# Attention stage of an eight-core adaLN block: queries copied into group order by ScalarE, with masks, waits, row sums and a weight load at other places

**Trace summary.** One profiled execution on the slowest core, in us unless ns is written; L12 is line 12 of the kernel. 1 busy time (PEld: TensorE's weight loads), 2 busy tenths in 40 slices (PEclk: granted clock), 3 DMA queues, 4 the chain that ended last, 5 costly groups with the idle time before them and its releaser, 6 DMA issues.

```text
span 3001.9 us, 50776 instructions; the slowest of 8 cores (2985.3 to 3001.9 us)
## 1 busy us (share of the span) xinstructions
PE 2878.3 (96%) x17114; PEld 1609.7 (54%) x17114; DVE 1841.1 (61%) x3112; ACT 1029.3 (34%) x1886; POOL 160.6 (5%) x292
## 2 busy tenths in 40 slices
PE   5799999898999998989999999999999999999999
PEld 2466555555567765766676444444444444444444
DVE  3588777865565666656765655565555555555653
ACT  1566555454233332333233222222222222222221
POOL 1011111110000000000000000000000000000000
PEclk8899999999999999999999999999999999999999
DMA  9977877486766656656676622222222212222122
GB/s 227 153 181 177 168 167 171 122 151 182 243 187 199 202 185 191 210 183 203 205 217 209 189 61 64 57 51 56 60 64 59 55 50 60 64 64 53 47 53 53
DMA packets 503559, 397.05 MB, mean 132 GB/s; under 512 B 352516, under 2 KB 397700, under 8 KB 502024
## 3 DMA queue, kind: packets, MB, share of 16 engines
q1 hardware_dynamic: 493320, 368.63, 44.8%
q0 software_dynamic: 9984, 25.17, 6.2%
HBM read 280.70 MB, written 83.90 MB: 121 GB/s over the span
## 4 chain that ended last, share of the span: by engine, by line
PE 66%; DMA 14%; DVE 8%; SPq 5%; issue 4%; ACT 1%; DVEq 0%; POOL 0%; ACTq 0%; POOLq 0%
PE P L1039 15%; PE P L1018 15%; PE P L1025 14%; PE P L941 7%; PE P L857 6%; DMA prep<-gT 3%; PE P L887 3%; SPq L449 3%; DMA prep<-uT 2%; DMA prep<-dT 2%; PE P L839 2%; DVE psums L1403 2%; PE P L898 1%; DMA scr_x<-hb 1%; PE P L799 1%
## 5 line engine op out<-in xcount | busy, mean ns | idle before, releaser
L1018 PE MATMUL P<-Gw,xqT 128*128 128x512 fp8e4 x2048 | 483.8, 379 | 4.4 <-ACT sg L1777 4.0
L1025 PE MATMUL P<-Uw,xqT 128*128 128x512 fp8e4 x2048 | 483.8, 379 | 0.0
L1777 ACT ACTIVATE sg<-P,gs 128x512 f32<-128x512 f32 x256 | 175.6, 687 | 815.2 <-PE P L1018 725.8
L941 PE MATMUL P<-PJ,hid 128*128 128x512 bf16 x2048 | 452.1, 380 | 1.3 <-ACT hid L1744 1.3
L1039 PE MATMUL P<-Dw,pT 128*128 128x512 fp8e4 x2048 | 447.1, 379 | 0.0
L1744 ACT ACTIVATE hid<-P,fcb_s 128x256 bf16<-128x256 f32 x512 | 214.7, 471 | 443.0 <-PE P L857 431.4
L1560 DVE TENSOR_TENSOR pbuf<-sg,P 128x512 f32<-128x512 f32 x256 | 175.3, 685 | 285.0 <-PE P L1025 274.5
L1018 PEld LDWEIGHTS P<-Gw,xqT 128*128 128x128 bf16 x2048 | 200.1, 98 | 246.9 <-issue 6.1
L1025 PEld LDWEIGHTS P<-Uw,xqT 128*128 128x128 bf16 x2048 | 200.4, 98 | 241.6
L1039 PEld LDWEIGHTS P<-Dw,pT 128*128 128x128 bf16 x2048 | 200.4, 98 | 241.6
L941 PEld LDWEIGHTS P<-PJ,hid 128*128 128x128 bf16 x2048 | 199.8, 98 | 236.3 <-issue 6.8
(11 more groups left out here) (122 smaller groups left out, 3040.0 us busy)
## 6 DMA issues: line engine op xcount, KB each, us to landing
prep<-gT SPq DMA_DIRECT2D x128, 256.0 KB, 3.6
prep<-uT SPq DMA_DIRECT2D x128, 256.0 KB, 3.6
prep<-dT SPq DMA_DIRECT2D x128, 256.0 KB, 3.6
xr<-x SPq DMA_DIRECT2D x32, 512.0 KB, 6.0
scr_x<-hb SPq DMA_DIRECT2D x32, 512.0 KB, 3.8
x2r<-scr_x SPq DMA_DIRECT2D x32, 512.0 KB, 7.3
xp<-x SPq DMA_DIRECT2D x32, 512.0 KB, 7.2
scr_x<-xp SPq DMA_DIRECT2D x32, 512.0 KB, 4.4
```

What stands on the lines that cost most here:

```text
L941: mm = t.matmul(out=bank[:], lhsT=hid[:, (kc + 16) % 32, 128 * j:128 * (j + 1)], rhs=PJ[:, kc, 512 * n:512 * (n + 1)], start=(kc == first) ...
L1018: mm = t.matmul(out=GB[n % 2][:], lhsT=xqT[i % 2][:, kc, :], rhs=Gw[:, kc, 512 * n:512 * (n + 1)], start=(kc == 0), stop=(kc == KC - 1))
L1025: mm = t.matmul(out=UB[n % 2][:], lhsT=xqT[i % 2][:, kc, :], rhs=Uw[:, kc, 512 * n:512 * (n + 1)], start=(kc == 0), stop=(kc == KC - 1))
L1777: a.activation(out=sg[k % 2][:], in_=(P[0], P[1])[n % 2][:], func=AF.Silu, scale=gs[i % 2][:]).then_inc(f_sg, 1)
```

**Timings so far.**

| what | value |
|---|---|
| time before, median of 3 (range) | 3020.67 us (3000.81 to 3311.43) |
| the profiled execution | 3003.44 us, span of its slowest core 3001.9 us |
| granted TensorE clock, cores 0 to 7 | 0.983 to 0.986 |
| TensorE busy, 153 to 700 us (attention) | 517.96 of 547 us |
| VectorE busy, 153 to 700 us | 428.49 of 547 us |
| ScalarE busy, 153 to 700 us | 317.54 of 547 us |
| TensorE busy, 0 to 153 us | 102.3 of 153 us |
| TensorE busy, 700 to 760 us | 48.54 of 60 us |
| TensorE busy, 760 to 1930 us (first MLP) | 1141.69 of 1170 us |
| TensorE busy, 1930 to 3002 us (second MLP) | 1067.83 of 1072 us |

**Task.**

```python
h  = layernorm(x) * (1 + ca) + sa                  # six rows of modulation from silu(c) @ wmod
xn = layernorm(h) * ln1_w + ln1_b
q, k, v = xn @ q_w.T, xn @ k_w.T, xn @ v_w.T       # each split into 16 heads of 64
q = elu(q) + 1 ; k = elu(k) + 1
kv    = einsum('bhnd,bhne->bnde', k, v)            # over the HEADS, for each token
qkv   = einsum('bhnd,bnde->bhne', q, kv)
qk    = einsum('bhnd,bnd->bhn', q, k.sum(axis=1))
h     = h + (qkv / qk[..., None]) @ o_w.T
h     = h + gelu(layernorm(h) @ fc_w.T) @ proj_w.T # first MLP, 4096 wide
x     = x + ga * h
x     = x + gb * ternary_ffn(layernorm(x) * (1 + cb) + sb)   # second MLP, int8-like acts
```

**Change tried.** ScalarE copies `Qd` into a new tile `Qp` in which the 128 (token, head) columns of a group lie side by side, in two halves per chunk (`q_groups`), and `attn_S` reads `Qp`. `Qp` lies at the place of `Qst`, so VectorE's writes to `Qst` wait for `attn_S` of the chunk before, and the DMAs into `Qd` wait for the copies. VectorE's `masks(a0)` stands ahead of the second tile's centering, and other steps of the norm stand later. In chunk 0 ScalarE writes both `xn` tiles ahead of the queries' eviction, and TensorE transposes one slot earlier. `Wo` is loaded after the first `Qd`; the cast pieces begin one chunk later. In the first MLP the wait for a store of chunk 13 stands at use 8 and not 0, and in the two chunks with `mod` steps 4 of these, and not 16, stand ahead of the norm's bias.

```diff
+    Qp = at("Qp", 72, [128, H * 128], BF16)
...
         elif c in MODC:
-            cut = [0, 16, max(16, n // 2)]
+            cut = [0, 4, 16]
...
                     s.wait_ge(kq_out, 8 * c + 8)
+                    if c > 0:
+                        s.wait_ge(qp_out, 2 * c)
                     head_split(Qd, Qst, qd_in)
...
+                    if c == 1:
+                        g.wait_ge(qd_in, 64)
+                        w_load(Wo, "oT", wo_in)
                     for j in range(2):
                         i = 2 * (c + 1) + j
                         rstd(ln_ag2, i + 1, mv2[j], va_out, 2 * (2 * (c + 1)) + 2 + j + 1, va[j],
...
-                    if c == 0:
-                        g.wait_ge(wq_in, 16)
-                        w_load(Wo, "oT", wo_in)
...
-                if 0 <= c < NX - 4:
+                if 1 <= c < NX - 3:
                     for _ in range(per):
                         cast_piece()
...
                 if st == 0:
                     t.wait_ge(kd_in, 64 * (c + 1))
-                    t.wait_ge(qd_in, 64 * (c + 1))
+                if st % 2 == 0:
+                    t.wait_ge(qp_out, 2 * c + st // 2 + 1)
...
                                       lhsT=Kd[64 * th:64 * th + 64, g::16],
-                                      rhs=Qd[64 * th:64 * th + 64, g::16],
+                                      rhs=Qp[64 * th:64 * th + 64, 128 * g:128 * g + 128],
...
-                    if c == 0 and back in (-3, -1):
-                        tr_x(1, (back + 3) // 2)
+                    if c == 0 and back in (-4, -2):
+                        tr_x(1, (back + 4) // 2)
...
-                if c > 0 and k == 4:
-                    v.wait_ge(qd_in, 64 * c)
+                if c > 0 and k in (4, 6):
+                    v.wait_ge(at_SB, 4 * (c - 1) + k - 2)
...
                 if nxt:
-                    ln_center(i1)
                     ln_scale(i0)
                 elu(c, 2)
                 if att:
                     masks(a0)
                 if nxt:
-                    ln_scale(i1)
+                    ln_center(i1)
                 if o2:
                     o_evac(c - 2, 0)
+                v_evac(c, 1)
                 if nxt:
                     ln_stats2(i0)
-                v_evac(c, 1)
-                if nxt:
-                    ln_stats2(i1)
+                    ln_scale(i1)
                 if att:
                     masks(a0 + 1)
                     quotient(a0)
+                if nxt:
+                    ln_stats2(i1)
                 elu(c, 3)
...
+            def q_groups(c, h):
+
+                a.wait_ge(qd_in, 64 * (c + 1))
+                a.activation(out=Qp[:, 1024 * h:1024 * (h + 1)].rearrange("p (g m) -> p g m", g=8),
+                             in_=Qd[:, :].rearrange("p (m g) -> p g m", g=16)[
+                                 :, 8 * h:8 * h + 8, :], func=AF.Identity).then_inc(qp_out, 1)
+
...
                 exp_relu(c, 0)
+                if c > 0:
+                    q_groups(c - 1, 0)
                 exp_relu(c, 1)
+                if c > 0:
+                    q_groups(c - 1, 1)
                 exp_relu(c, 2)
...
-                exp_relu(c, 4)
+                if c > 0:
+                    exp_relu(c, 4)
                 for j in range(2):
                     if c + 1 < NX:
                         xn_tile(2 * (c + 1) + j)
                     else:
                         xn2_tile(j)
-                    if j == 0:
+                    if j == 0 and c > 0:
                         exp_relu(c, 5)
+                if c == 0:
+                    exp_relu(c, 4)
+                    evac4(c + 1, 0)
+                    exp_relu(c, 5)
...
+                    if c == 0 and u in (1, 3):
+                        q_groups(NX - 1, u // 2)
                     a.wait_ge(fc_mm, 32 * c + 2 * u + 2)
-                    if c == 0 and u == 0:
+                    if c == 0 and u == 8:
                         for j in range(2):
                             a.wait_ge(*x2_stored(NX - 3, j))
```

More of the change, by code:

```diff
@@ L207, in build_nc @@
     kq_mm = sem("kq_mm"); kq_act = sem("kq_act"); kq_out = sem("kq_out")
-    kd_in = sem("kd_in"); qd_in = sem("qd_in")
+    kd_in = sem("kd_in"); qd_in = sem("qd_in"); qp_out = sem("qp_out")
     at_ln = sem("at_ln"); at_SA = sem("at_SA"); at_SB = sem("at_SB"); at_mask = sem("at_mask")
@@ L1718, in _ @@
                         xn2_tile(j)
-                    if j == 0:
+                    if j == 0 and c > 0:
                         exp_relu(c, 5)
+                if c == 0:
+                    exp_relu(c, 4)
+                    evac4(c + 1, 0)
+                    exp_relu(c, 5)
                 if c > 0:
                     recip(a0 + 2)
-                evac4(c + 1, 0)
+                if c > 0:
+                    evac4(c + 1, 0)
                 exp_relu(c, 6)
+                if c == 0:
+                    evac4(c + 1, 1)
                 exp_relu(c, 7)
-                evac4(c + 1, 1)
+                if c > 0:
+                    evac4(c + 1, 1)
                 if c > 0:
```

**After the run.** The edit saved 1.0% of the run time.

The changed kernel takes 2978.38 us (median of 4, 2976.3 to 2979.75); in the same comparison the kernel before takes 3016.57 us (median of 4, 3000.81 to 3311.43). The ratio is 0.9898, 95% interval [0.9875, 0.9921]: faster by 1.0%, about 31 us. Forecast were 2947 us. Executions over 1.5% longer than the fastest of their kernel, 3311.43 us among them, are left out of every ratio here; that leaves one experiment with two executions and no interval, and of the trace of the ungrouped copies, where one die ran at a lower granted clock, only the four cores of the other die are read.

What follows compares the result with a forecast made beforehand. The prediction took TensorE to set the time where the change acts; 26 + 9 + 6 + 10 = 51 us off the 3003 us profiled, and a few more as later gaps shrink, gave 2947 us, range 2915 to 2985.

Steps and rivals of the forecast that it cites:

- A score step saves 0.4 us, 26 us in all: Attention score matmuls: contiguous rows save a little over half of 43 us, 0.4 us a step, 26 us.
- The copies cost 1.3 us each, and off the path: 30 copies in the attention stage and two behind it, 1.3 us each, 40 us of ScalarE, off the path.
- Masks ahead of norms get nothing of their own: VectorE's masks placed ahead of norms: no gain of their own in the sum.
- The start gains 12 us, less 3 for the weight load: Start: xn before the queries' eviction and Wo held back gain 12 us, less 3 for Wo arriving later.
- The wait at the first MLP shrinks from 8.7 to about 3 us, 6 us: First MLP: 8.7 us of waiting shrinks to some 3, as the next output product still needs its DMA; 6 us.
- The 9.6 us gap ahead of the norm's bias closes, 10 us: With 4 modulation steps ahead of the bias, the 9.6 us gap closes; 10 us with its slow start.
- The rival: Copies wait for Qd, hold back evictions, starve TensorE of banks: 5 us in 15 chunks, 75 us, 3027 us; slower 0.04.

Runs made afterwards that it cites:

- ungrouped copies: The changed kernel with ScalarE's copies reading Qd in order, without the grouping, so scores pair other heads and tokens; ratio to the kernel before 0.9857 [0.9819, 0.9896].

**Why the prediction was wrong in size and right in direction.**

The kernel became faster by 1.0%, ratio 0.9898 [0.9875, 0.9921], about 31 us against the 51 us and more that were forecast. The main cause of what it gained is a step that was given nothing: VectorE masks the scores ahead of the second tile's centering. With that order of masks and norms alone the ratio is 0.9911 [0.9883, 0.994], about 27 us, and a steady attention chunk (the mean of ten) falls from 38.4 to 36.4 us. The copies of the queries, forecast as the largest gain, are worth nothing in sum: with all of the change but the copies the ratio is 0.9887 [0.9858, 0.9916]. So the right direction is in part luck: the largest term of the sum brought nothing, and a term put at nothing brought most of what was gained. Below, TensorE's lead is how much sooner than before it begins the same transposes.

- **"A score step saves 0.4 us, 26 us in all": right in direction, too small.** A step went from 1.08 to 0.40 us, 0.68 us at 64 places, 43.5 us of TensorE's time; busy time of the score matmuls fell from 73.7 to 30.4 us. The forecast counted only a little over half of this, as the weights are still read one element in sixteen; but these set no limit: a weight load took 146 ns (median) before and after, and a step of eight matmuls took 0.40 us all the same, 50 ns a matmul like those on contiguous rows (25.5 us over 512). That reading one element in sixteen is slow agrees with the Trainium skill, "SBUF — State Buffer", section "Door 1: The DMA port swizzle", which says that full bandwidth needs at least two accesses to the same 16-byte line and that a line for each access costs a penalty; here elements of two bytes lie 32 bytes apart, and a matmul took 144 ns and not 59 (30.4 us over 512).
- **"The copies cost 1.3 us each, and off the path": the step that failed.** A copy takes 2.09 us, as it reads one element in sixteen as well; a copy of as many elements in order takes 1.07 us. (The 1.3 us, given without a row, is near what writing `xn`, 128x1024 elements read in order, takes before: 1263 ns.) And it is on the path. ScalarE's utilisation (218.74 of 367 us before) says that there is room, not where. That `Qd` lands before the copies was nearly right: over ten steady chunks they waited 1.9 us for it. But the second copy of a chunk stood ahead of the third eviction of keys; VectorE's masks stand behind the join of that eviction; and what VectorE does for the next chunk's `xn` stands behind the masks. With each copy made twice a steady chunk grew by 4.4 us for 4.2 us added. With the second copy one place later, at the same cost, the chunk fell from 36.9 to 35.5 us. VectorE's joins of the keys (`Kst`) show the wait, 173 to 540 us (busy us, mean ns | idle before, releaser), after the change and with the copy one place later:

```profile
L1201 DVE SCALAR_TENSOR_TENSOR Kst<-Eb,Rb 128x512 bf16<-128x512 bf16 x40 | 27.5, 688 | 24.9 <-ACT Rb L1699 24.9
```

```profile
L1201 DVE SCALAR_TENSOR_TENSOR Kst<-Eb,Rb 128x512 bf16<-128x512 bf16 x40 | 27.5, 686 | 9.3 <-ACT Rb L1699 9.3
```

  The Trainium skill, "TensorE: Matmul & The Clock Gate", in its table of specifications, gives ScalarE and VectorE strictly first-in, first-out queues; the traces agree, since no eviction passed a copy that stood ahead of it: the third began at 409.31 us in a chunk whose copy ran from 407.35 to 409.43.
- **"Masks ahead of norms get nothing of their own": wrong, and the largest miss on the other side.** Before, the second tile's centering waited for a store, 19.4 us over ten chunks, and the masks behind it came 5.67 us after the scores were begun, with two matmuls of the sums and all numerators waiting. With the masks ahead the centering no longer waits, the masks come after 2.52 us, and TensorE's idle time between 173 and 540 us fell from 14.9 to 4.6 us. VectorE's centering, 173 to 540 us, before and with the new order alone:

```profile
L1074 DVE SCALAR_TENSOR_TENSOR hb<-xr,mv,g 128x1024 f32<-128x1024 f32 x20 | 25.6, 1281 | 19.4 <-DMA scr_x<-hb 19.4
```

```profile
L1074 DVE SCALAR_TENSOR_TENSOR hb<-xr,mv,g 128x1024 f32<-128x1024 f32 x20 | 25.5, 1276 | 0.0
```

  By these two traces idle time makes about 1.1 us of the 2.0 us that a chunk fell; the rest is shorter busy time of TensorE, at a mean granted clock there of 1.00 and not 0.99, and no run separates it. The gains of masks and copies do not add: the order brought TensorE to be the limit of the chunk at 36.4 us; the copies then took 2.7 us a chunk off TensorE, moved the masks back to 4.42 us, and TensorE's idle time rose to 32.2 us. With the second copy one place later 1.0 of the 2.7 us came through (35.5 us a chunk against 36.5 without copies).
- **"The start gains 12 us, less 3 for the weight load": 7.5 us gained, and 5.9 given back.** TensorE reached chunk 1 7.5 us sooner and was only 1.6 us ahead at chunk 3 (medians; the cores of one trace lie up to 4 us on either side). The copies are not needed for that: without them the lead fell from 6.6 to 0.3 us. What is seen is that the load of `Wo`, issued at 104.7 and not 86.4 us, moved the crowd on the DMA engines by about 20 us and did not remove it. The sums over two stretches of 20 us (the last two columns are the DMA engines' busy share and GB/s), before:

```profile
92.00:112.00 20.00, 13.34 (x104) 10.21 (x104) 9.46 (x15) 13.04 (x30) 1.45 (x4) 0.91 1.05 151
112.00:132.00 20.00, 15.87 (x108) 9.26 (x108) 11.91 (x21) 7.40 (x16) 2.50 (x6) 0.75 0.74 172
```

and after:

```profile
92.00:112.00 20.00, 15.06 (x116) 10.46 (x113) 9.81 (x16) 14.60 (x30) 3.43 (x5) 0.91 0.43 77
112.00:132.00 20.00, 13.91 (x113) 9.25 (x114) 14.43 (x25) 12.01 (x24) 2.53 (x6) 0.78 1.04 197
```

  In the kernel with all but the copies TensorE stood 8.5 us in that stretch waiting for the values' DMA:

```profile
PE P L823 <- DMA Vg<-scr_v: 8.5, 1, 8.5
```

  This wait is 5.3 to 10.3 us on its eight cores, and at most 1.6 us on any core of the kernel with the new order alone, whose weight load stands at the old place. But that kernel, level with the kernel before at chunk 1 (99.3 us), came to chunk 3 2.4 us later (175.9 us), so a part of what was given back may lie in the order. That the weight load causes the rest is argued from the traces; a kernel with only the load back at its old place was not run.
- **"The wait at the first MLP shrinks from 8.7 to about 3 us, 6 us": right.** It shrank to 3.31 us, and the lead grew by 6.1 us there, from 19.6 to 25.7.
- **"The 9.6 us gap ahead of the norm's bias closes, 10 us": it closed, but most of the time was given back.** That gap stood at chunk 10 of the first MLP; one of 10.1 us at chunk 8, which the forecast left out of its sum, closed too, and the lead grew by 9.9 us there. But the rows' sums now come to TensorE late, as VectorE reaches them behind its background work (read from its order, not tested). TensorE's waits after, in the two chunks that follow the sums:

```profile
1212.53 1.09 PE L980 MATMUL P<-acc,onecol 128*128 128x512 f32 x2 [1.64 <-DVE acc L1450]
...
1334.63 1.88 PE L980 MATMUL P<-acc,onecol 128*128 128x512 f32 x2 [3.89 <-DVE acc L1450]
```

  From 1110 to 1440 us TensorE waited 19.7 us before and 12.6 us after: 5.5 for the sums, 4.0 for `xn` and 3.1 for `x2r`. At chunk 12 3.5 us of lead were left of both gaps (29.0 less 25.5).
- **The rival**, that the copies wait for `Qd`, hold back the evictions and starve TensorE of banks at 5 us a chunk, was right in one step of three: evictions were held back. The copies hardly waited for `Qd` (1.9 us over ten chunks); it was their own 2.09 us. And from 153 to 660 us after the change TensorE waited mostly for `xn` (16.6 us) and the DMA of `amid` (11.6 us), and no wait for an eviction of keys or queries to free a bank is among those of 0.6 us and more. The price was the 2.7 us a chunk that the score steps had saved and a little more (36.9 us a chunk with the copies, 36.5 without).

**What to carry to other kernels.**

Work moved from the busiest engine to one with room is free only where it stands behind what others wait for; find the instruction that the new one will hold back, and follow who waits for that. A busy share of 60% does not say so, but one chunk of the timeline does: here moving a copy of 2.09 us by one place in ScalarE's program was worth 1.4 us of a 36.9 us chunk. And where two edits shorten the same loop, add neither's saving to the other's: first ask which engine sets the loop once the first is made.

**What the runs showed of the hardware that was not expected.**

ScalarE's copy of 128x1024 bf16 takes 2.09 us when it reads one element in sixteen (32 bytes apart) and 1.07 us when it reads in order. On TensorE the same stride in the moving rows made a 64x128 matmul cost 144 ns and not 59, while weight loads with that stride kept 146 ns in both kernels, and eight matmuls with them took 0.40 us all the same. The Trainium skill, "ScalarE: Activation LUTs", section "What ACT_TABLE_LOAD costs", gives an ACTIVATE with immediate scale and bias 186 ns and 0.833 ns an element, which is an estimate of 1.04 us for 1024 elements by that page; the copy in order agrees with its 1.07 us, and the strided one takes twice that.
